# Decoder block on one core: the order of VectorE's work, and a wait of GpSimd, in the first and last batch rows

### Which function is being tuned?

```python
def reference(x, ctx, ...):                 # x, ctx: (8, 256, 256)
    # gated slot attention: q, k = swish(x@Wq), swish(x@Wk); v = x@Wv
    # f = log_sigmoid(x@Wf)/8; s = 1-exp(f); a scan over tokens with a key and a value memory,
    # softmax over 64 slots, 4 heads; o normed by its head's rms, then @ Wo
    x = layernorm(x + attn(x))
    # retention, 16 heads of 16: q from x, k and v from ctx, rotary (xpos) on q and k, decay mask,
    # ret = (q k^T * mask) v, normed per head, times silu(x @ g_w.T + g_b), then @ out_w.T + out_b
    x = layernorm(x + retention(x, ctx))
    # feed-forward: gelu(x @ w1 + b1) @ w2 + b2, 1024 hidden
    x = layernorm(x + ffn(x))
    return x
```

### What was edited?

- In the prologue VectorE writes row 1's q (`p_swish`) ahead of the attention's output norm (`a_normed`), and splits the normed output (`onT`) ahead of the lower part of `OW`. ScalarE computes q's tanh ahead of the gates of row 1.
- The lower part of `RQG` (128x1024) is made in two halves. The first stays in the prologue; the second is made in `step(2, 1, 0, None)`, behind the keys' rope and ahead of the split of `x1T`. TensorE's waits on the count of lower parts follow.
- In the last step VectorE does `b_normed` ahead of the split of `x1T`, row 6's `b_norm` and the split of `onT` ahead of row 7's keys' rope, and the sum of the two rope parts behind row 7's first residual and behind GpSimd's root (`s_rsA`). TensorE transposes row 7's `kx` two feed-forward pieces and one product later.
- In the rest, GpSimd waits for row 7's roped queries (`s_qx`) before it makes the lower part of the second half of `W2`.

```diff
@@ TensorE @@
             def b_q(i):
                 pe.wait_ge(s_x1T, i + 1)
-                pe.wait_ge(s_pwl, 6)
+                pe.wait_ge(s_pwl, 8)
                 project(bank[5], x1T, RQG2, s_bqp)
...
             def b_project(i, b=0):
                 pe.wait_ge(s_rgT, i + 1)
-                pe.wait_ge(s_pwl, 7)
+                pe.wait_ge(s_pwl, 8)
...
             i = B - 1
-            b_kxT(i, 6)
             ffn_up(0, 2)
             ffn_down(0, 0)
             ffn_up(0, 3)
+            b_kxT(i, 6)
             b_x1T(i)
@@ ScalarE @@
             p_v(1)
+            p_tanh(1, 6, s_qp, s_thq, s_k, 1)
             a_gates(1)
-            p_tanh(1, 6, s_qp, s_thq, s_k, 1)
             p_tanh(1, 5, s_kp, s_thk, s_q, 2)
@@ VectorE @@
+            def split_query_weights(k):
+                split_lower(RQG2[1][:, k, :], RQG[:, k, :], RQG2[0][:, k, :], s_pwh, 6, s_pwl)
...
                 if b is not None:
                     rope_k(b)
-                if late:
-                    split_bank(x1T, 5, s_x1Th, b, s_x1T)
                 if c is not None:
                     b_normed(c, 4)
-                if not late:
-                    split_bank(x1T, 5, s_x1Th, b, s_x1T)
+                if second:
+                    split_query_weights(1)
+                split_bank(x1T, 5, s_x1Th, b, s_x1T)
...
                 if late:
-                    b_rope(a, bank[5], s_bkp, kc, ks, 1, s_kcs, s_kxTp, s_Stp)
                     b_norm(b)
                 if a is not None:
                     split_bank(onT, 3, s_onTh, a, s_onT)
                 if late:
-                    b_rope_sum(a, s_kcs, kx, kc, ks, s_kx)
+                    b_rope(a, bank[5], s_bkp, kc, ks, 1, s_kcs, s_kxTp, s_Stp)
                     lower(0, 0)
                     a_residual(a, 7)
+                    dve.wait_ge(s_rsA, B)
+                    b_rope_sum(a, s_kcs, kx, kc, ks, s_kx)
...
             forget(5)
             split_weights(1)
-            split_weights(2)
+            split_query_weights(0)
             forget(6)
             a_norm(0)
             scale_weights2()
+            p_swish(1, 6, s_thq, qTs, s_q)
             a_normed(0)
-            p_swish(1, 6, s_thq, qTs, s_q)
             p_swish(1, 5, s_thk, kTs, s_k)
+            split_bank(onT, 3, s_onTh, 0, s_onT)
             split_weights(3)
-            split_bank(onT, 3, s_onTh, 0, s_onT)
             a_keys(1)
@@ GpSimd @@
             i = B - 1
             b_norm2(i - 1)
             b_gated(i - 1)
+            pool.wait_ge(s_qx, B)
+            pool.nop(nofuse=True)
             split_down_weights(1)
```

### What did one profiled run look like?

One profiled execution on the slowest core, in us unless ns is written; L12 is line 12 of the kernel. 1 busy time (PEld: TensorE's weight loads), 2 busy tenths in 40 slices (PEclk: granted clock), 3 DMA queues, 4 the chain that ended last, 5 costly groups with the idle time before them and its releaser, 6 DMA issues.

```text
span 379.3 us, 8930 instructions
## 1 busy us (share of the span) xinstructions
PE 367.8 (97%) x3382; PEld 332.4 (88%) x3382; DVE 288.4 (76%) x565; ACT 220.0 (58%) x399; POOL 170.0 (45%) x141
## 2 busy tenths in 40 slices
PE   8999999999999999999999999999989999999994
PEld 6789897998899899899989989988877889989893
DVE  4588797699699969979978996898576578483745
ACT  4999569556457445564645645666463355472640
POOL 2023136655474475456547447435743293240403
PEclk9999999999999999999999999999999999999999
DMA  7758120110011001011001103100000001010011
GB/s 235 222 163 282 30 57 2 29 55 2 3 32 51 0 28 55 0 28 55 0 0 28 55 0 113 56 2 2 0 3 2 0 2 55 3 47 10 1 57 55
DMA packets 9320, 17.25 MB, mean 45 GB/s; under 512 B 1360, under 2 KB 3792, under 8 KB 8912
## 3 DMA queue, kind: packets, MB, share of 16 engines
q1 hardware_dynamic: 9296, 16.92, 13.6%
HBM read 14.82 MB, written 2.10 MB: 45 GB/s over the span
## 4 chain that ended last, share of the span: by engine, by line
PE 83%; DVE 7%; issue 3%; ACT 3%; POOL 2%; DMA 1%; POOLq 0%; SPq 0%; DVEq 0%; ACTq 0%
PE bank L489 20%; PE bank L649 10%; PE bank L642 10%; PE bank L429 7%; PE bank L386 5%; PE bank L574 5%; PE bank L591 4%; PE bank L347 3%; PE bank L480 2%; PE bank L443 2%; PE bank L419 2%; PE bank L446 2%; PE bank L444 2%; PE bank L462 1%; PE bank L410 1%
## 5 line engine op out<-in xcount | busy, mean ns | idle before, releaser
L1616 POOL TENSOR_TENSOR rr<-rvar,Half 128x24 f32<-128x24 f32 x8 | 33.4, 4173 | 19.9 <-DVE rvar L1344 19.9
L1147 ACT ACTIVATE hid<-bank,B 128x512 f32<-128x512 f32 x32 | 22.0, 687 | 31.3 <-PE bank L642 30.9
L1337 DVE TENSOR_TENSOR work_c<-bank,Mask 128x512 f32<-128x512 f32 x48 | 30.3, 685 | 10.8 <-PE bank L574 10.8
L649 PE MATMUL bank<-W2h,hidh 128*128 128x256 f32 x128 | 36.5, 285 | 0.1
L649 PE MATMUL bank<-W2h,hidl 128*128 128x256 f32 x128 | 35.9, 281 | 0.0
L649 PE MATMUL bank<-W2l,hidh 128*128 128x256 f32 x128 | 35.9, 280 | 0.0
L1189 DVE TENSOR_TENSOR hidl<-hid,hidh 128x512 fp32r<-128x512 f32 x32 | 22.9, 727 | 15.7 <-ACT hidh L1149 15.6
L642 PE MATMUL bank<-x2Th,W1h 128*128 128x512 f32 x64 | 25.8, 404 | 0.0
L649 PEld LDWEIGHTS bank<-W2h,hidh 128*128 128x128 f32 x128 | 24.1, 188 | 1.8 <-issue 0.9
L912 ACT ACTIVATE x<-x1b,nmB,rsB 128x256 f32<-128x256 f32 x16 | 8.7, 593 | 28.5 <-POOL nmB L1603 28.5
L642 PE MATMUL bank<-x2Th,W1l 128*128 128x512 f32 x64 | 25.2, 394 | 0.0
(11 more groups left out here) (242 smaller groups left out, 1345.5 us busy)
## 6 DMA issues: line engine op xcount, KB each, us to landing
work_c<-in_x_feat SPq DMA_DIRECT2D x8, 256.0 KB, 3.0
cT<-in_c_feat SPq DMA_DIRECT2D x8, 256.0 KB, 2.9
xres<-in_x_tok SPq DMA_DIRECT2D x8, 256.0 KB, 2.7
W<-in_w SPq DMA_DIRECT2D x2, 1024.0 KB, 6.5
xTp<-in_x_feat SPq DMA_DIRECT2D x7, 256.0 KB, 2.6
out_rows<-xo SPq DMA_DIRECT2D x3, 512.0 KB, 2.6
work_b<-in_rope SPq DMA_DIRECT2D x1, 1024.0 KB, 6.0
out_rows<-xo SPq DMA_DIRECT2D x4, 128.0 KB, 2.0
```

Source lines behind the costliest of these rows:

```text
L649: last = mm(down_out(n, t), h[:, f % HR, t * P:(t + 1) * P], w, start=f == 0 and m == 0 and (t % 2 == 0 or not whole), stop=f == NF - 1 an ...
L1147: activation(hid[:, f % HR, :], bank[up_bank(n, f)][:], ACT.Gelu, bias=B1[:, f:f + 1]).then_inc(s_h, 1)
L1337: v.tensor_tensor(quarters(Sb[n % RS], 4), quarters(bank[banks[n % len(banks)]][:], 4), causal_four, ALU.mult).then_inc(s_Sb, 1)
L1616: g.tensor_tensor(rr[:, 0:EARLY], rvar[:, 0:EARLY], Half[:, 0:EARLY], ALU.pow).then_inc(s_rr, 1)
```

### How fast was the old version?

| | us |
|---|---|
| median of 3 runs | 380.99 (380.97 to 381.16) |
| the profiled execution | 381.12 |
| its span | 379.3 |
| TensorE matmul (PE) busy | 367.8 (97%) |
| TensorE weight load (PEld) busy | 332.4 (88%) |
| VectorE (DVE) busy | 288.4 (76%) |
| ScalarE (ACT) busy | 220.0 (58%) |
| GpSimd (POOL) busy | 170.0 (45%) |

### What was predicted before the run?

TensorE, busy for 97% of the span, was taken to bound the kernel; closing waits of 0.82 + 0.80 + 1.36 = 2.98 us, put at 3.1 us with pipeline fill, gave 377.9 us, range 376.9 to 379.4 us.

### What happened to the run time?

The kernel now needs 0.79% less time.

The changed kernel takes 377.46 us (median of 5 runs, 377.31 to 378.96) against 380.99 us before (median of 5 runs, 380.27 to 381.16): 3.5 us less. The ratio of the times is 0.9921, with a 95% interval of 0.9907 to 0.9936. The profiled execution took 377.46 us, its span is 375.6 us, and the granted clock is 0.999 as before.

The account below looks back on a forecast made before the run.

Parts of the forecast that it names:

- 2.98 us of waits read from the rows: TensorE's waits in the prologue, last step and row 7's query transpose: 0.82 + 0.80 + 1.36 us, all expected to go.
- 0.1 us more: Behind each gap on TensorE: pipeline fill gives a little more, small new waits take a little; 3.1 us instead of 2.98.
- GpSimd's wait: Row 7's query transpose: with GpSimd held back until the rope sum is done, TensorE's 1.36 us gap should go.
- the wait of 0.82 us for the attention output's lower part: Prologue: the output product waits for onT's lower part behind OW's 0.68 us split; the new order should remove 0.82 us.
- the moved half of a weight's split: RQG's moved half costs about 0.7 us, in a step where VectorE has a wait of 0.8 us at that place.
- the three waits of the last step: Last step: norm ahead of split and rope behind split should close 0.23, 0.37 and 0.20 us, 0.80 us in all.
- The way to the other side: GpSimd's later split stretches VectorE work, RQG's half delays x1T 0.7 us; time stays near 381.2 us (within 0.2%: 0.05).

### Why was the prediction right, and which step of it failed?

**The main cause.** The kernel is 3.5 us faster because TensorE, which bounds it, waits less in four places: its operands now come in the order in which it needs them. The largest part is GpSimd's. Before, its 2.37 us split of W2 ran beside VectorE's sum of row 7's rope parts; the sum took 2.18 us instead of 0.69 us, and TensorE waited 1.36 us for it ahead of the transpose of row 7's queries, which started 0.09 us after the sum's end. Making GpSimd wait for the sum, alone on the old kernel, shortened that stretch of TensorE from 8.25 to 6.76 us; taking only this wait out of the changed kernel brought the 2.17 us sum and a gap of 1.35 us back, and 379.13 us instead of 377.46 us.

**How the sum is held up.** In the old trace the split ended at 278.94 us and the sum at 279.49 us, 0.55 us later, where the sum alone takes 0.69 us. Both of the sum's operands are in SBUF. In the changed kernel three VectorE instructions with one operand in PSUM ran beside the same split, wholly or in part, and kept 0.68, 0.41 and 0.69 us. The Trainium skill, page "SBUF — State Buffer", section "Who interferes with whom", says that a VectorE instruction with two SBUF inputs contends with a GpSimd instruction that reads SBUF, because its second input comes through a shared read interface. The same section says that this contention is an exclusive lock. The traces agree for the split: 2.18 us beside it and 0.69 us away from it, and an end 0.55 us behind the split's. They don't agree for every GpSimd instruction. In the old kernel the sum of row 7's keys started 0.43 us after a GpSimd power of 128x24 elements, ended 3 us ahead of it, and was not held up:

```profile
265.10 4.17 POOL L1616 TENSOR_TENSOR rr<-rvar,Half 128x24 f32<-128x24 f32 x1 [1.55 <-DVE rvar L1344]
265.53 0.68 DVE L1318 TENSOR_TENSOR work_c<-work_c 128x512 f32<-128x512 f32 x1
```

For this power the measurement stands against the page's rule. So not every GpSimd instruction beside it holds such a sum up; what sets the two apart was not tested.

**The size.** The forecast was 377.9 us: 2.98 us of waits read from the rows and 0.1 us more. The four stretches gave 1.08 us (0.82 forecast), 0.56 us (0.23), 0.34 us (0.37 and 0.20) and 1.48 us (1.36), 3.46 us in all. By themselves in the old kernel, the prologue's part gave 0.94 us, the norm ahead of the split 0.55 us and GpSimd's wait 1.49 us of TensorE's time. They add, because each is followed by work that TensorE bounds: the 159 us of steps between them changed by 0.04 us.

**The prologue.** It was said that the wait of 0.82 us for the attention output's lower part would go, and that the moved half of a weight's split would fit in a wait of VectorE. Both hold. Behind that half, 0.68 us long, VectorE still waited 0.21 us for the next input, so the query product was not delayed. With this part alone the output product came 1.14 us earlier, of which 0.16 us was lost again in a small new wait of TensorE.

**The step that failed.** The forecast said that the three waits of the last step (0.23 us for the gated retention, 0.37 us for row 7's normed output, 0.20 us for x1) would all close. Only the first did. The last stayed at 0.20 us. In the old kernel GpSimd's root took 1.14 us beside VectorE's split of a hidden tile. Row 7's rope sum was now put behind that root and ahead of that split, and the root fell to 0.70 us; but the sum then ran beside the tiny product that follows the root, and that one rose from 0.19 to 0.64 us. ScalarE's x1 began 1.57 us after the root's start in both kernels. With the sum behind the product instead, the product took 0.19 us, x1 began 1.14 us after the root's start, and TensorE's wait was gone (a single run, 376.73 us). The wait for the normed output closed in part: its bracket is gone, but the output product still starts 0.41 us after the matmul ahead of it, where such matmuls start 0.23 us apart, and the load of its weights still waits 0.45 us for that output's lower part (0.79 us before). VectorE now starts that part 0.03 us after ScalarE has written the upper one, so what is left of the wait is no longer set by VectorE's order. The two waits together gave 0.34 us instead of 0.57 us. The total was met all the same because other terms were too small, and that these errors had opposite signs is luck.

**The terms that were too small.** A wait in the rows was taken as what its removal gives, with 0.1 us added for all. Matmuls of 256 columns start about 0.12 us apart but are 0.28 us long in the records, and idle time is counted from the end of the last, so about 0.16 us of each wait is not in the bracket. With the norm ahead of the split alone, the transposes started 0.40 us earlier, for a bracket of 0.23 us; with the rope sum behind the product, those of x1 started 0.37 us earlier, for one of 0.20 us. The group behind a wait is also longer, 0.65 to 0.66 us for four transposes against 0.60 us without one. That explains all of the rope sum's 0.42 us, and 0.46 us of the norm's 0.55 us. The rest of the norm's gain came at later groups, within 4 us; its cause stays open.

**The way to the other side.** It was that GpSimd's split, now later, would stretch other work of VectorE. It did stretch one instruction, the lower part of a hidden tile, to 0.96 us, but its matmuls came 7 us later.

### What carries over to other kernels?

Where TensorE is nearly always busy, list its few remaining waits and put ahead, on the engine that feeds each, what it waits for; fill that engine's own waits with what is moved away. Where a VectorE instruction with both operands in SBUF takes much longer than its like (here 2.18 us instead of 0.69 us), look for a GpSimd instruction beside it and move either behind the other. If it is VectorE that holds up a chain of short GpSimd instructions, place its work behind the whole chain, not behind the first of them, or the delay only moves one instruction on. Read a wait of TensorE at its weight loads too: a wait can be left there with no bracket at the matmul. Run each part alone, and compare stretches between the same matmuls.

### What did the runs show that had not been expected?

The first microseconds differed from trace to trace by up to 0.6 us, which is as much as some parts of the change are worth. The third forget product started at 14.51 us in the trace before, at 14.36 us in the changed kernel, and at 13.93, 14.22, 13.95, 14.30 and 13.92 us in the five other kernels of this document, with code ahead of it that none of them changed. So a difference of two spans holds more than the change does, and the stretches, not the total times, carry the sums above. The prologue's stretch has a spread of its own: 45.33, 45.36, 45.43 and 45.47 us in the four kernels that share the new prologue, against 46.41 us in the three with the old one, so its gain is 0.94 to 1.08 us. GpSimd can be the one that is held up, too: its product of 128x2 elements took 0.64 us beside VectorE's sum, which had started 0.11 us before it, and 0.19 us alone. Its root of 128x2 elements took 1.14 us beside a VectorE split that had started 0.11 us before it, and 0.70 us alone.
